# Statistics by column groups, a last scatter in two banks, and masks inside a norm: one change to a two-layer gated block on eight cores

## The chip, the cores and the metric

The kernel runs on the 8 cores of one Trainium2 chip, two dies of four cores each. Each core has five engines with instruction streams of their own: TensorE (PE; its weight loads are shown apart as PEld), VectorE (DVE), ScalarE (ACT), GpSimd (POOL) and SyncE (SP), which here only issues DMAs. Every core computes one of eight independent sequences, so there is no traffic between cores. The metric is the device time of the slowest core. Matrix products are written to PSUM, which has eight banks of 512 fp32 columns in each of 128 partitions; the code calls them `bank(0)` to `bank(7)`.

## The reference

Each core has x of 256 tokens by 256 columns and a context of the same shape. Four residual steps follow each other, and each begins with a layer norm of x:

```
x = x + tanh(g_xattn[0]) * L0_xattn(layernorm(x), ctx, ctx, mask)   # 16 heads of 16, key mask, q/k/v projections
x = x + tanh(g_ffn[0])   * L0_ffn(layernorm(x))                     # 8 experts, each takes its 64 best tokens
x = x + tanh(g_xattn[1]) * L1_xattn(layernorm(x), ctx, ctx)         # 16 heads of 16, causal, no projections
x = x + tanh(g_ffn[1])   * L1_ffn(layernorm(x))                     # shared SwiGLU + routed SwiGLU, top 2 of 8
def _layernorm(x): return (x - mean(x)) / sqrt(var(x) + 1e-5)
```

In the second attention q is the normalised x itself, without a projection, and its scores are scaled by 1/4. In the expert step, an expert's rows are multiplied by their gates and added back to the tokens they came from.

## The kernel before

A core holds its 256 tokens as two token tiles of 128 (`TT` = 2); `xs` is x, and stays in SBUF. All instructions are placed by hand: each engine's stream is written out in its own block, and streams meet at semaphores (`wait_ge`, `then_inc`). Within an engine the order is that of the code.

**Layer norms.** `moments(i)` on VectorE takes a `bn_stats` over the 256 columns of each token tile (line 486) and a `bn_aggr` of its six numbers to mean and variance (489), which raises `mv_ok`. GpSimd's `rstd(i)` adds eps (302) and raises to the power -1/2 (303). VectorE's `norm` (494) subtracts and multiplies. TensorE then transposes the result. In the norm of the second attention (i = 2) GpSimd's addition also carries a factor that puts the score scale into q. Norms 1, 2 and 3 lie between the four steps, where little else can run.

**Attention.** Heads come in four groups of four (`NG`, `GH`). Two heads (a pair) are scored at a time; VectorE takes row maxima (504, or 507 and 508 in the causal layer), TensorE turns them (841), VectorE adds them to q (514), and scores are taken again by key for ScalarE's exponentials (385). In the causal layer masks are added by a product of the identity with a triangle of -1e30, which opens each bank before its scores (777, 781). Values times probabilities (862) are copied (393, 519), turned (874), and added to x by VectorE in three parts (`OUT_PARTS`): the first holds head groups 0 and 1, the others one group each. A part is a reciprocal (527), a product (528) and an addition to `xs` (529). Between the parts VectorE waits for TensorE's transposes.

**Experts.** The eight experts run as four pairs and eight weight chunks (`CHUNKS`). TensorE multiplies gate and up (1045), turns the hidden values (1058) and multiplies down (1071). VectorE multiplies a pair's rows by their gates into a high and a low part (652, 654), and TensorE scatters both to the tokens with one-hot matrices (1079). All four pairs accumulate in bank 7 (`SCATTER`); after the last, one VectorE addition of 512 columns adds them to `xs` (673). The weight chunks come by SP's DMAs into rings of 4 (gate and up) and 5 (down) slots; from chunk 4 on each waits until TensorE has finished with its slot (270, 273).

**Fillers.** `keep_warm(n, b)` (752) issues n products of a zero tile into a free bank. They compute nothing that is used. In norm 2, three follow each of the signals that x is added, that the moments are there, and that the power is there.

**Into the second attention.** After the fillers, TensorE turns q in four groups (1122), writes the masks of the first four heads, and scores them. ScalarE copies the turned q to SBUF (372), behind a list of weight conversions (459): the last step's weights are split into a high part by ScalarE and a low part by GpSimd (355), in 14 pieces (`PIECES`), eight of `w2` and then six of the other three weights.

Of the kernel before, what the change touches and what calls it, by code (L numbers as in the profile page):

```python
# [10 lines left out]
ALU = mybir.AluOpType  # L11
# [50 lines left out]
GATHER, GATES = (5, 6), (3, 7)  # L62
HIDDEN_BANKS = ((4, 5), (6, 0))
# [31 lines left out]
def build_program(nc, x, ctxT, ctx, keys1, mask, bqk, vector, gates, wq, wk, wv, gate_up, down,  # L95
                  ws_in, w1s, ws_out, w2, out):
    with ExitStack() as keep:
# [40 lines left out]
        st = [sb(f"st{i}", [P, TT, 6]) for i in range(4)]  # L138
# [66 lines left out]
        dve_step, act_step, pool_step = sem("dve_step"), sem("act_step"), sem("pool_step")  # L205
# [28 lines left out]
        zeros_ok, pads_ok, bias_ok, x2_ok = sem("zeros_ok"), sem("pads_ok"), sem("bias_ok"), sem("x2_ok")  # L234

# [50 lines left out]
        def _(pool):  # L286
# [10 lines left out]
            chain = Chain(pool, pool_step)  # L297
# [52 lines left out]
            rstd(2, SCALE ** -2)  # L350
# [9 lines left out]
        def _(act):  # L360
# [4 lines left out]
            def take_q(layer, g):  # L365
                a = A[layer]
                act.wait_ge(a["q_ps"], g + 1)
                if layer == 0:
                    act.activation(q_t[:, g, :], place_of(Q_BANK[g]), ACT.Identity, bias=qk_bias[:, 0, g:g + 1], scale=SCALE)\  # L369
                       .then_inc(a["q_ok"], 1)  # L370
                else:
                    act.activation(q_t[:, g, :], place_of(TURNED_Q[g]), ACT.Copy).then_inc(a["q_ok"], 1)
# [17 lines left out]
            def take_values(layer, g):  # L390
                a = A[layer]
                act.wait_ge(a["pv_ps"], g + 1)
                act.activation(o_t[:, g, :], bank(VM)[:, 0:S], ACT.Copy).then_inc(a["ot_ok"], 1)

# [56 lines left out]
            for i, (raw, part_of) in enumerate(PIECES):  # L451
                if i == 0:
                    act.wait_ge(loaded["w2"], 16)
                    act.wait_ge(up_ps, CHUNKS - 3)
                elif i == NE1:
                    act.wait_ge(loaded["w1"], 48)
                    act.wait_ge(up_ps, CHUNKS)
                    act.wait_ge(down_ps, CHUNKS - 2)
                act.activation(part_of[HI], raw, ACT.Copy).then_inc(w_hi, 1)
            for g in range(NG):  # L460
                take_q(1, g)
            exponentials(1)
# [19 lines left out]
        def _(dve):  # L482
            chain = Chain(dve, dve_step)

            def moments(i):
                got = [chain.add(dve.bn_stats(st[i][:, t, :], xs[:, t, :])) for t in range(TT)]
# [70 lines left out]
            moments(0)  # L557
# [46 lines left out]
            moments(1)  # L604
# [52 lines left out]
            for j in range(CHUNKS):  # L657
# [15 lines left out]
            dve.tensor_tensor(xs[:], xs[:], bank(SCATTER).rearrange("p (t d) -> p t d", t=TT), ALU.add).then_inc(x2_ok, 1)  # L673
            dve.wait_ge(x2_ok, 1)


            moments(2)
# [14 lines left out]
            moments(3)  # L692
# [55 lines left out]
        def _(pe):  # L748
# [44 lines left out]
            def scores(layer, pairs, keyed, warm=0):  # L793
# [12 lines left out]
                for n in heads * layer:  # L806
                    for t in range(TT):
                        hide_later_keys(n, t)
# [157 lines left out]
            def warm_through_norm(layer, i):  # L966
# [3 lines left out]
                for ready, n in ((A[layer]["x_ok"], len(OUT_PARTS)), (mv_ok[i], TT), (rs_ok[i], 1)):  # L970
# [103 lines left out]

            def scatter(pair):
                for part in (HI, LO):
                    pe.wait_ge(y_ok, 2 * pair + part + 1)
                    for t in range(TT):
                        last = pe.matmul(bank(SCATTER)[:, t * D:(t + 1) * D], hot_t[:, t, pair, :], y_p[part][:, pair % 2, :],
                                         start=False, stop=(pair == NPAIR - 1 and part == LO), skip_group_check=True)  # L1080
# [32 lines left out]
            scatter(NPAIR - 1)  # L1113


            for ready, n in ((x2_ok, 1), (mv_ok[2], TT), (rs_ok[2], 1)):
                pe.wait_ge(ready, n)
                keep_warm(WARM, GATE[0])
            pe.wait_ge(A[1]["q_in"], TT)
            for g in range(NG):  # L1120
# [3 lines left out]
                last.then_inc(A[1]["q_ps"], 1)  # L1124
            pe.wait_ge(loaded["keys1"], 16 * GH)
            scores(1, (0, 1), ())
# [136 lines left out]
```

## Time and profile before

| | us |
|---|---|
| median of 3 runs | 171.86 (171.78 to 171.87) |
| the profiled execution, its own time | 172.16 |
| its span on the slowest core (core 0) | 170.4 |
| spans of the eight cores | 168.9 to 170.4 |
| busy, core 0: PE, DVE, ACT, POOL | 152.6, 76.6, 53.1, 28.5 |

The span runs from the first to the last instruction of a core; the time also holds what lies around it (1.76 us here). TensorE is busy 90% of the span, but fillers and products that wait inside the engine count as busy, so the share alone does not make it the bound. The stages on core 0 are the first attention until about 39 us, norm 1 until 42, the choice of tokens until 55, the experts until 114, norm 2 until 118, the second attention until 143, norm 3 until 146, and the last step.

### The profile page before, as it was taken

The numbers are of one execution on the slowest core, as the hardware profiler recorded it, in microseconds if no ns is written. First come the engines' busy times: TensorE is split into PE (matmuls) and PEld (weight loads), VectorE is DVE, ScalarE is ACT, GpSimd is POOL, SyncE is SP. The second block draws the span as 40 slices with busy tenths as digits, with TensorE's granted clock in tenths as the row PEclk, the third lists the DMA queues.
The fourth block names the chain that finished last, engine by engine and source line by source line (L and its number), as shares of the span: only waits on it lengthen the run. The fifth ranks groups of instructions, "written<-read, shape, count | busy, mean of one in ns | idle before, by whom it ended". The sixth has DMA issues, their size and how long they took to land.

```text
span 170.4 us, 2797 instructions; the slowest of 8 cores (168.9 to 170.4 us)
## 1 busy us (share of the span) xinstructions
PE 152.6 (90%) x1101; PEld 88.7 (52%) x1101; DVE 76.6 (45%) x199; ACT 53.1 (31%) x107; POOL 28.5 (17%) x49
## 2 busy tenths in 40 slices
PE   7998999878598999999999999969899887999991
PEld 2766565532333573353553543635576653598881
DVE  7549365355497421112112121152465635345983
ACT  3411443450500016022022022489135254335000
POOL 4590000002200000000000000006999300100000
PEclk9999999999959999999999999995999999999999
DMA  5499999999970039999999999920000000000000
GB/s 140 108 258 277 292 327 390 344 294 360 333 267 15 0 127 292 289 296 315 342 312 310 325 389 335 326 105 0 4 0 4 0 0 4 0 0 6 0 31 31
DMA packets 4336, 30.87 MB, mean 181 GB/s; under 512 B 666, under 2 KB 932, under 8 KB 2148
## 3 DMA queue, kind: packets, MB, share of 16 engines
q1 hardware_dynamic: 4304, 30.69, 55.7%
q8 instruction: 9, 0.15, 0.4%
q14 instruction: 3, 0.02, 0.1%
q10 hardware_dynamic: 20, 0.01, 0.0%
HBM read 30.43 MB, written 0.26 MB: 180 GB/s over the span
## 4 chain that ended last, share of the span: by engine, by line
PE 57%; DVE 20%; DMA 13%; issue 3%; ACT 3%; POOL 1%; POOLq 0%; DVEq 0%
DMA gu_s<-in_gate_up 13%; PE ps L1045 10%; PE ps L766 7%; PE ps L752 7%; DVE xn L738 5%; PE ps L1071 4%; PE ps L1177 4%; PE ps L773 3%; PE ps L905 2%; PE ps L862 2%; PE ps L894 2%; DVE top L622 2%; PE ps L1058 2%; PE ps L874 2%; PE ps L841 2%
## 5 line engine op out<-in xcount | busy, mean ns | idle before, releaser
L752 PE MATMUL ps<-zerosb 128*128 128x512 bf16 x88 | 28.3, 445 | 3.9 <-DVE zerosb L542 1.0
L1045 PE MATMUL ps<-gu_s,qk 128*64 128x512 f32 x128 | 30.6, 601 | 0.5 <-DMA gu_s<-in_gate_up 0.5
L385 ACT ACTIVATE probs<-ps 128x512 f32<-128x512 f32 (+1 forms) x32 | 15.2, 549 | 20.2 <-PE ps L773 20.2
L660 DVE TENSOR_TENSOR probs<-probs,ps 128x512 f32<-128x512 f32 x8 | 5.5, 688 | 32.3 <-PE ps L1045 30.9
L302 POOL TENSOR_SCALAR rs<-mv 128x2 f32<-128x2 f32 x4 | 0.8, 191 | 109.4 <-DVE mv L489 109.4
L752 PEld LDWEIGHTS ps<-zerosb 128*128 128x128 bf16 x88 | 8.3, 108 | 17.4 <-issue 4.0
L1045 PEld LDWEIGHTS ps<-gu_s,qk 128*64 128x64 f32 x128 | 8.4, 136 | 13.0 <-issue 11.4
L1071 PE MATMUL ps<-wd_s,probs 128*64 128x256 f32 x128 | 15.2, 381 | 0.0
L438 ACT ACTIVATE probs<-ps 128x512 f32<-128x512 f32 x8 | 4.8, 598 | 32.0 <-PE ps L1045 32.0
L355 POOL TENSOR_TENSOR w_lo<-w_s,w_hi 128x512 fp32r<-128x512 f32 x10 | 12.4, 1273 | 0.9 <-DVE q_nat L494 0.9
L1071 PEld LDWEIGHTS ps<-wd_s,probs 128*64 128x64 f32 x128 | 8.9, 137 | 6.3 <-issue 2.4
L504 DVE TENSOR_REDUCE minus_max<-ps 128x4 f32<-128x1024 f32 x8 | 9.7, 1223 | 4.6 <-PE ps L766 4.6
L766 PE MATMUL ps<-qk 32*128 32x256 f32 x64 | 7.9, 399 | 1.3 <-ACT qk L369 0.6
L773 PE MATMUL ps<-qk 32*128 32x256 f32 x64 | 7.7, 396 | 0.5 <-DVE qk L514 0.5
L862 PE MATMUL ps<-probs,v_aug 128*32 128x256 f32 (+1 forms) x128 | 7.7, 358 | 0.4 <-DVE qk L514 0.4
L738 DVE SCALAR_TENSOR_TENSOR xn<-ps,wd,xn 128x256 f32<-128x256 f32 x14 | 6.8, 484 | 0.9
L766 PEld LDWEIGHTS ps<-qk 32*128 32x128 f32 x64 | 4.9, 184 | 4.0 <-ACT qk L369 1.6
L514 DVE TENSOR_TENSOR qk<-qk,ps 128x256 f32<-128x256 f32 x8 | 3.4, 419 | 7.5 <-PE ps L841 7.5
L773 PE MATMUL ps<-qk,k_t 32*128 32x256 f32 (+1 forms) x64 | 6.5, 347 | 0.3 <-DVE qk L514 0.3
L766 PE MATMUL ps<-k_t,qk 32*128 32x128 f32 (+1 forms) x64 | 6.5, 348 | 0.2 <-DVE qk L514 0.2
L1058 PEld LDWEIGHTS ps<-ident,probs 128*128 128x128 f32 x32 | 3.4, 140 | 6.2 <-issue 4.9
L1156 PE MATMUL ps<-w_hi,hid_hi 128*128 128x512 f32 x16 | 6.2, 391 | 0.0
(210 smaller groups left out, 244.7 us busy)
## 6 DMA issues: line engine op xcount, KB each, us to landing
gu_s<-in_gate_up SPq DMA_DIRECT2D x8, 2048.0 KB, 17.6
wd_s<-in_down SPq DMA_DIRECT2D x8, 1024.0 KB, 20.0
w_s<-in_w SPq DMA_DIRECT2D x1, 2048.0 KB, 15.2
wsi_s<-in_ws_in SPq DMA_DIRECT2D x1, 512.0 KB, 10.4
w_s<-in_w1s SPq DMA_DIRECT2D x1, 512.0 KB, 11.1
xs<-in_x SPq DMA_DIRECT2D x1, 256.0 KB, 3.4
wk_s<-in_wk SPq DMA_DIRECT2D x1, 256.0 KB, 3.5
ctxT_s<-in_ctxT SPq DMA_DIRECT2D x1, 256.0 KB, 4.8
```

The costliest lines, as they stand in the source:

```text
L355: pool.tensor_tensor(part_of[LO], raw, part_of[HI], ALU.subtract).then_inc(w_lo, 1)
L385: act.activation(probs[g % 2][:, h, 0:width], bank(B_BANKS[layer][m])[:, 0:width], ACT.Exp).then_inc(a["p_ok"], 1)
L504: dve.tensor_reduce(m[:, :, h:h + 2, MAX_ROW], ps[:, b:b + 2, :].rearrange("p b (t k) -> p t b k", t=TT), AX, ALU.max, negate=True).then_i ...
L738: dve.scalar_tensor_tensor(out=acc[:, t, :], in0=bank(OUT_BANKS[t][e // 2])[:, e % 2 * D:(e % 2 + 1) * D], scalar=wd1[:, t, e:e + 1], in1= ...
L752: pe.matmul(bank(b).rearrange("p (a b) -> p a b", a=4), zerosb[:], bcast(zerosb[:], 1, 4), start=True, stop=True, skip_group_check=True)
L766: return pe.matmul(bank(n % GH)[:, k0:k1], q_t[j:j + HW, g, t * P:(t + 1) * P], k_t[layer][j:j + HW, g, 0:k1 - k0], start=(layer == 0), st ...
L773: return pe.matmul(bank(B_BANKS[layer][m])[:, t * S:t * S + S - lo], k_t[layer][j:j + HW, g, t * P:(t + 1) * P], q_t[j:j + HW, g, lo:S], s ...
L862: last = pe.matmul(bank(VM)[32 * hh:32 * hh + 32, lo:S], v_aug[layer][:, t, GH * g + hh, :], probs[g % 2][:, hh, t * S:t * S + S - lo], st ...
L1045: last = pe.matmul(bank(banks[j % 2])[64 * e:64 * e + 64, :], xin[:, d, 2 * pair + e, :], gu_s[j % GU_SLOTS][:, w, e, d, :], start=(d == 0 ...
L1058: last = pe.transpose(bank(HT[j % 2])[:, i * P:(i + 1) * P], h_s[:, j % 2, i * P:(i + 1) * P], ident[:])
L1071: last = pe.matmul(bank(DOWN)[64 * e:64 * e + 64, 0:D], hT_s[:, j % 2, i, 64 * e:64 * e + 64], wd_s[j % WD_SLOTS][:, e, i, :], start=(c == ...
L1177: last = pe.matmul(bank(HIDDEN_BANKS[i][k])[:, c * S:(c + 1) * S], w[a][:, d, lo:lo + P], xn3_p[b][:, d, :], start=(n == 0 and d == 0), st ...
```

## The change

Five things change.

1. The statistics of norms 1 and 3 are taken by head groups of 64 columns, as soon as an output part has added them: group 0 of both token tiles behind the first part, groups 1 and 2 behind the second, group 3 at the end. The aggregation reads 24 numbers of a tile instead of 6. Norms 0 and 2 keep one statistic over 256 columns.
2. The addition of eps moves from GpSimd to VectorE; `mv_ok` is raised once, behind it. The score scale leaves norm 2 and stands in ScalarE's copy of q.
3. Pairs 0 to 2 stay in bank 7 and are added to `xs` before the last down product is waited for. The last pair is scattered to banks 0 and 1, one for each token tile, with a signal for each; VectorE adds the tiles one after the other.
4. One filler stands ahead of the last scatter and two behind it. The masks of the first four heads are written once x is added, ahead of the other fillers.
5. q's groups 0 to 2 are turned ahead of the first scores and group 3 behind them; ScalarE copies q ahead of the last six weight pieces.

```diff
-            def rstd(i, factor=1.0):
-                pool.wait_ge(mv_ok[i], TT)
-                chain.then(pool.tensor_scalar(rs[i][:, 0, :], mv[i][:, :, 1], EPS, factor, ALU.add, ALU.mult))
+            def rstd(i):
+                pool.wait_ge(mv_ok[i], 1)
                 pool.tensor_tensor(rs[i][:, 1, :], rs[i][:, 0, :], half[:], ALU.pow).then_inc(rs_ok[i], 1)
...
-            for i, (raw, part_of) in enumerate(PIECES):
...
+            high_parts(0, NE1)
             for g in range(NG):
                 take_q(1, g)
+            high_parts(NE1, len(PIECES))
             exponentials(1)
...
+            def statistics(i, t, part=None):
+                src = xs[:, t, :] if part is None else xs[:, t, GH * W * part:GH * W * (part + 1)]
+                return chain.add(dve.bn_stats(st[i][:, t, part or 0, :], src))
+            def moments(i, got):
                 for t in range(TT):
                     dve.wait_ge(dve_step, got[t])
-                    dve.bn_aggr(mv[i][:, t, :], st[i][:, t, :]).then_inc(mv_ok[i], 1)
+                    chain.add(dve.bn_aggr(mv[i][:, t, :], st[i][:, t, :, :].rearrange("p g s -> p (g s)")))
+                dve.wait_ge(dve_step, chain.n)
+                dve.tensor_scalar(rs[i][:, 0, :], mv[i][:, :, 1], EPS, None, ALU.add).then_inc(mv_ok[i], 1)
...
             def attention_output(layer):
-                for g0, n in OUT_PARTS:
+                for part, (g0, n) in enumerate(OUT_PARTS):
                     add_output(layer, g0, n)
                     if g0 == 0:
                         take_values(layer, 2)
+                    if part < 2:
+                        dve.wait_ge(A[layer]["x_ok"], part + 1)
+                    for group in ((0,), (1, 2), ())[part]:
+                        for t in range(TT):
+                            statistics(2 * layer + 1, t, group)
...
+            dve.wait_ge(scat_ps, NPAIR - 1)
+            chain.add(dve.tensor_tensor(xs[:], xs[:], bank(SCATTER).rearrange("p (t d) -> p t d", t=TT), ALU.add))
             dve.wait_ge(down_ps, CHUNKS)
-            dve.wait_ge(scat_ps, NPAIR - 2)
             take_pair(NPAIR - 1)
-            dve.wait_ge(scat_ps, NPAIR)
-            dve.tensor_tensor(xs[:], xs[:], bank(SCATTER).rearrange("p (t d) -> p t d", t=TT), ALU.add).then_inc(x2_ok, 1)
+            dve.wait_ge(dve_step, chain.n)
+            for t in range(TT):
+                dve.wait_ge(scat_last, t + 1)
+                dve.tensor_tensor(xs[:, t, :], xs[:, t, :], bank(LAST_SCATTER[t])[:, 0:D], ALU.add).then_inc(x2_ok, 1)
...
-            scatter(NPAIR - 1)
-            for ready, n in ((x2_ok, 1), (mv_ok[2], TT), (rs_ok[2], 1)):
-                pe.wait_ge(ready, n)
-                keep_warm(WARM, GATE[0])
-            pe.wait_ge(A[1]["q_in"], TT)
-            for g in range(NG):
...
+            keep_warm(1, HT[0])
+            scatter_last()
...
+            keep_warm(2, HT[0])
+            for ready, n in ((x2_ok, TT), (mv_ok[2], 1), (rs_ok[2], 1)):
+                pe.wait_ge(ready, n)
+                if ready is x2_ok:
+                    for head in range(GH):
+                        for t in range(TT):
+                            hide_later_keys(head, t)
+                keep_warm(WARM, HT[0])
+            pe.wait_ge(A[1]["q_in"], TT)
+            for g in range(3):
+                turn_q(g)
             pe.wait_ge(loaded["keys1"], 16 * GH)
-            scores(1, (0, 1), ())
+            scores(1, (0, 1), (), masked=True)
+            turn_q(3)
             pe.wait_ge(A[1]["q_ok"], NG)
             keep_warm(3, 6)
```

TensorE from the last down products to the second attention's masks, before (`y_hi` and `y_lo` are the last pair's scaled rows, `zerosb` a filler, `q_nat` the normalised x, `causal_q` the masks):

```order
L1071 MATMUL ps<-wd_s,probs 64x256 x16
L1079 MATMUL ps<-y_hi,hot_t 128x256 x2
L1079 MATMUL ps<-y_lo,hot_t 128x256 x2
L752 MATMUL ps<-zerosb 128x512 x9
L1122 MATMUL ps<-ident,q_nat 128x128 x8
L777 MATMUL ps<-causal_q,identb 128x128 x8
L766 MATMUL ps<-k_t,qk 128x128 x4
L766 MATMUL ps<-k_t,qk 128x256 x4
L752 MATMUL ps<-zerosb 128x512 x3
L777 MATMUL ps<-causal_q,identb 128x128 x4
```

The same place in the change:

```order
L1091 MATMUL ps<-wd_s,probs 64x256 x16
L772 MATMUL ps<-zerosb 128x512
L1099 MATMUL ps<-y_hi,hot_t 128x256 x2
L1099 MATMUL ps<-y_lo,hot_t 128x256 x2
L772 MATMUL ps<-zerosb 128x512 x2
L797 MATMUL ps<-causal_q,identb 128x128 x8
L772 MATMUL ps<-zerosb 128x512 x9
L1148 MATMUL ps<-ident,q_nat 128x128 x6
L786 MATMUL ps<-k_t,qk 128x128 x4
L786 MATMUL ps<-k_t,qk 128x256 x4
L1148 MATMUL ps<-ident,q_nat 128x128 x2
L772 MATMUL ps<-zerosb 128x512 x3
```

The eight masks moved from between q's transposes and the scores to the time before the nine fillers, three fillers are new, and two of q's transposes moved behind the scores.

VectorE in the output of the second attention and norm 3, in the change (the first attention reads the same):

```order
L538 RECIPROCAL rden<-ps 128x2x8
L539 TENSOR_TENSOR o_nat<-ps,rden 128x2x128
L540 TENSOR_TENSOR xs<-xs,o_nat 128x2x128
L530 COPY o_t<-ps 128x256
L492 BN_STATS st<-xs 128x6 x2
L538 RECIPROCAL rden<-ps 128x2x4
L539 TENSOR_TENSOR o_nat<-ps,rden 128x2x64
L540 TENSOR_TENSOR xs<-xs,o_nat 128x2x64
L492 BN_STATS st<-xs 128x6 x4
L538 RECIPROCAL rden<-ps 128x2x4
L539 TENSOR_TENSOR o_nat<-ps,rden 128x2x64
L540 TENSOR_TENSOR xs<-xs,o_nat 128x2x64
```

The statistics between the parts are new; before, two statistics stood behind the third part alone, and two stand there still.

## Rows read from the trace of the kernel before

**Rows 1.** Spans and mean granted clocks (us from first to last instruction), two cores

```profile
core 0: 170.4 us, clock 0.980
...
core 6: 169.3 us, clock 0.988
```

**Rows 2.** Chain that ended last, core 0: start us, us, what

```profile
39.25 0.75 DVE st L486 x2
...
115.43 2.57 PE ps L752 x6
```

**Rows 3.** Busy time by stretch, core 0: stretch, length, engines, PEclk, DMA share, GB/s

```profile
113.00:114.00 1.00, 0.63 (x4) 0.30 (x2) 0.41 (x2) 1.00 (x4) 0.00 (x0) 1.00 0.11 43
114.00:115.00 1.00, 0.57 (x3) 0.21 (x3) 0.96 (x3) 1.00 (x4) 0.00 (x0) 1.00 0.01 2
...
116.00:117.00 1.00, 1.00 (x4) 0.24 (x3) 0.54 (x2) 1.00 (x3) 0.43 (x1) 0.50 0.00 0
```

**Rows 4.** The same view, core 0, norm 1

```profile
39.00:40.00 1.00, 0.73 (x3) 0.21 (x3) 0.97 (x4) 0.00 (x0) 0.00 (x0) 1.00 0.97 336
```

**Rows 5.** The same view, core 6, norm 2

```profile
116.00:117.00 1.00, 0.77 (x5) 0.21 (x3) 0.54 (x2) 1.00 (x3) 0.43 (x1) 1.00 0.00 0
```

**Rows 6.** Timeline, core 0: start, us, engine, line, operation, [idle before <-releaser]

```profile
36.41 0.21 DVE L527 RECIPROCAL rden<-ps 128x8 f32<-128x8 f32 x1 [0.53 <-PE ps L874]
...
38.36 0.21 DVE L527 RECIPROCAL rden<-ps 128x8 f32<-128x8 f32 x1 [1.08 <-PE ps L874]
...
39.92 0.30 DVE L489 BATCH_NORM_AGGREGATE mv<-st 128x2 f32<-128x6 f32 x2
...
40.30 0.19 POOL L302 TENSOR_SCALAR rs<-mv 128x2 f32<-128x2 f32 x1 [27.51 <-DVE mv L489]
40.58 0.72 POOL L303 TENSOR_TENSOR rs<-rs,half 128x2 f32<-128x2 f32 x1
```

**Rows 7.** Timeline, core 0, output of the second attention

```profile
141.37 0.29 DVE L529 TENSOR_TENSOR xs<-xs,o_nat 128x128 f32<-128x128 f32 x1
...
142.53 0.21 DVE L527 RECIPROCAL rden<-ps 128x8 f32<-128x8 f32 x1 [0.87 <-PE ps L874]
```

**Rows 8.** Groups of VectorE by shape: names, shapes, count | busy us, mean ns | idle

```profile
L486 DVE BATCH_NORM_STATS2 st<-xs 128x6 f32<-128x256 f32 x8 | 3.0, 418 | 0.1
...
L729 DVE TENSOR_SCALAR wd<-wd,tg 128x16 f32<-128x16 f32 x1 | 0.2, 235 | 0.0
```

**Rows 9.** Timeline, core 0, last pair

```profile
112.09 0.48 DVE L652 TENSOR_SCALAR y_hi<-ps,gate_of 128x256 fp32r<-128x256 f32 x1 [4.36 <-PE ps L1071]
...
113.14 0.50 PE L1079 MATMUL ps<-y_lo,hot_t 128*128 128x256 f32 x2
113.68 0.69 DVE L673 TENSOR_TENSOR xs<-xs,ps 128x512 f32<-128x512 f32 x1 [0.59 <-PE ps L1079]
```

**Rows 10.** Timeline, core 6, from q's transposes to the first exponentials

```profile
117.25 0.86 PEld L1122 LDWEIGHTS ps<-ident,q_nat 128*128 128x128 f32 x8 [0.44 <-DVE q_nat L494]
...
117.73 1.21 ACT L372 ACTIVATE qk<-ps 128x256 f32<-128x256 f32 x4 [0.17 <-PE ps L1122]
...
118.80 0.94 PE L766 MATMUL ps<-k_t,qk 32*128 32x128 f32 x16
...
119.67 0.82 PE L752 MATMUL ps<-zerosb 128*128 128x512 bf16 x3
...
120.97 0.38 PE L777 MATMUL ps<-causal_q,identb 128*128 128x128 bf16 x4 [0.48 <-DVE minus_max L508]
...
124.42 0.87 ACT L385 ACTIVATE probs<-ps 128x384 f32<-128x384 f32 x2 [5.48 <-PE ps L773]
```

**Rows 11.** Waits of the DMA queue: us in total, times, longest

```profile
SPq L270 <- PE ps L1045: 61.0, 4, 45.8
```

**Rows 12.** Groups of ScalarE by shape, as in rows 8

```profile
L459 ACT ACTIVATE w_hi<-w_s 128x512 fp32r<-128x512 f32 x10 | 5.4, 614 | 0.8 <-DMA w_s<-in_w 0.8
...
L372 ACT ACTIVATE qk<-ps 128x256 f32<-128x256 f32 x4 | 1.4, 382 | 0.2 <-PE ps L1122 0.2
```

More of the change, by code:

```diff
@@ L62 @@
 GATHER, GATES = (5, 6), (3, 7)
+LAST_SCATTER = (0, 1)
 HIDDEN_BANKS = ((4, 5), (6, 0))
@@ L137, in build_program @@
         xn3, xn3T = xn, xnT
-        st = [sb(f"st{i}", [P, TT, 6]) for i in range(4)]
+        st = [sb(f"st{i}", [P, TT, (1, NG)[i % 2], 6]) for i in range(4)]
         mv = [sb(f"mv{i}", [P, TT, 2]) for i in range(4)]
@@ L393, in take_values, with high_parts @@
                 act.activation(o_t[:, g, :], bank(VM)[:, 0:S], ACT.Copy).then_inc(a["ot_ok"], 1)
+            def high_parts(first, end):
+                for i in range(first, end):
+                    raw, part_of = PIECES[i]
+                    if i == 0:
+                        act.wait_ge(loaded["w2"], 16)
+                        act.wait_ge(up_ps, CHUNKS - 3)
+                    elif i == NE1:
+                        act.wait_ge(loaded["w1"], 48)
+                        act.wait_ge(up_ps, CHUNKS)
+                        act.wait_ge(down_ps, CHUNKS - 2)
+                    act.activation(part_of[HI], raw, ACT.Copy).then_inc(w_hi, 1)
             act.dma_start(maski[0:1, :], mask).then_inc(loaded["mask"], 16)
@@ L556, in _ @@
             dve.wait_ge(loaded["x"], 16)
-            moments(0)
+            moments(0, [statistics(0, t) for t in range(TT)])
             dve.wait_ge(loaded["mask"], 16)
@@ L601, in _ @@
             attention_output(0)
-            moments(1)
+            moments(1, [statistics(1, t, NG - 1) for t in range(TT)])
             norm(1, lambda t: xn2[:, t, :])
@@ L668, in _ @@
                     take_pair(pair)
+            dve.wait_ge(scat_ps, NPAIR - 1)
+            chain.add(dve.tensor_tensor(xs[:], xs[:], bank(SCATTER).rearrange("p (t d) -> p t d", t=TT), ALU.add))
             dve.wait_ge(down_ps, CHUNKS)
[L670 removed]
             take_pair(NPAIR - 1)
[L672 to L677 removed]
+            dve.wait_ge(dve_step, chain.n)
+            for t in range(TT):
+                dve.wait_ge(scat_last, t + 1)
+                dve.tensor_tensor(xs[:, t, :], xs[:, t, :], bank(LAST_SCATTER[t])[:, 0:D], ALU.add).then_inc(x2_ok, 1)
+            got = []
+            for t in range(TT):
+                dve.wait_ge(x2_ok, t + 1)
+                got.append(statistics(2, t))
+            moments(2, got)
             norm(2, lambda t: q_nat[:, t, :, 0:W])
@@ L691, in _ @@
             attention_output(1)
-            moments(3)
+            moments(3, [statistics(3, t, NG - 1) for t in range(TT)])
             norm(3, lambda t: xn3[:, t, :])
@@ L791, in bank_is_free, with scores @@
                         pe.wait_ge(A[layer]["mx_ok"], PAIRS - 1 + B_BANKS[layer][m] // 2)
-            def scores(layer, pairs, keyed, warm=0):
+            def scores(layer, pairs, keyed, warm=0, masked=False):
                 a = A[layer]
@@ L805, in scores @@
                     keep_warm(warm, B_BANKS[layer][keyed[0]])
-                for n in heads * layer:
+                for n in heads * (layer and not masked):
                     for t in range(TT):
@@ L969, in warm_through_norm @@
                 keep_warm(WARM, VM)
-                for ready, n in ((A[layer]["x_ok"], len(OUT_PARTS)), (mv_ok[i], TT), (rs_ok[i], 1)):
+                for ready, n in ((A[layer]["x_ok"], len(OUT_PARTS)), (mv_ok[i], 1), (rs_ok[i], 1)):
                     pe.wait_ge(ready, n)
@@ L1073, in go_down, with scatter_last @@
                 last.then_inc(down_ps, 1)
+            def scatter_last():
+                for part in (HI, LO):
+                    pe.wait_ge(y_ok, 2 * (NPAIR - 1) + part + 1)
+                    for t in range(TT):
+                        last = pe.matmul(bank(LAST_SCATTER[t])[:, 0:D], hot_t[:, t, NPAIR - 1, :], y_p[part][:, (NPAIR - 1) % 2, :],
+                                         start=(part == HI), stop=(part == LO))
+                        if part == LO:
+                            last.then_inc(scat_last, 1)
             def scatter(pair):
@@ L1079, in scatter @@
                         last = pe.matmul(bank(SCATTER)[:, t * D:(t + 1) * D], hot_t[:, t, pair, :], y_p[part][:, pair % 2, :],
-                                         start=False, stop=(pair == NPAIR - 1 and part == LO), skip_group_check=True)
+                                         start=False, stop=(pair == NPAIR - 2 and part == LO), skip_group_check=True)
                 last.then_inc(scat_ps, 1)
@@ L1124, in _ @@
                 last.then_inc(A[1]["q_ps"], 1)
+            keep_warm(2, HT[0])
[3 more added lines that the diff above has]
+                    for head in range(GH):
+                        for t in range(TT):
+                            hide_later_keys(head, t)
[3 more added lines that the diff above has]
+                turn_q(g)
             pe.wait_ge(loaded["keys1"], 16 * GH)
-            scores(1, (0, 1), ())
+            scores(1, (0, 1), (), masked=True)
+            turn_q(3)
             pe.wait_ge(A[1]["q_ok"], NG)
```

19 lines of the change are left out of this document (5 added, 14 removed).

## The prediction

> **What bounds the kernel now.** I read the cores first. Core 0 spans 170.4 us, core 6 169.3; the mean granted clock is at most 0.980 (core 0) on five cores and at least 0.988 (core 6) on three [rows 1]. The program is the same on all of them, so something slows TensorE on five.
>
> The chain of waits of core 0 says where to look. At each of the three inner norms it runs through VectorE's statistics (0.75 us for the pair at 39.25, and the same in the other two), and in the second it then holds six of the tensor engine's filler products for 2.57 us [rows 2]. Fillers should never bound anything. The table by stretch shows why they do: on core 0 the granted clock is 1.00 (2.4 GHz) until past 115 and 0.50 (1.2 GHz) from 116 [rows 3], so that a filler takes 0.43 us instead of some 0.22. Before the fall the engine was busy 0.63 and 0.57 of the two microseconds; in the norm after the first attention it was busy 0.73 of a microsecond like it and kept its clock [rows 3, 4]. Core 6 keeps 1.00 through the same microsecond [rows 5]. The addition of the scattered pairs starts at 113.68 on core 0 [rows 9], and the row reads the same on core 6, so the 1.1 us between their spans [rows 1] is the price of the fall and nothing else.
>
> **The change part by part.** The profiled execution took 172.16 us for a span of 170.4; I count against 172.16.
>
> *Statistics by column groups.* VectorE is idle between the output parts of an attention: 0.53 us before the second part's reciprocal, 1.08 before the third's [rows 6], 0.87 before the third's in the second attention [rows 7]. The change puts two statistics of 64 columns into the first gap and four into the second; two are left behind the last part. One over 256 columns takes 0.418 us [rows 8]. How a duration grows with columns is read from two additions: 128 columns 0.29 [rows 7], 512 columns 0.69 [rows 9], so 0.40/384 = 1.04 ns per column. A statistic of 64 columns is then 0.418 - 192 x 0.00104 = 0.22. The pair's second begins 0.33 after its first (0.75 - 0.42), so short ones begin 0.13 apart. Two take 0.35, four 0.61: both fit their gaps (0.53, 0.87) and cost nothing. The wait ahead of them is for VectorE's own addition, 0.03; behind it stand only the statistics and the next part's reciprocal, which TensorE's transposes release later anyway. The last two take 0.35 instead of 0.75: **-0.40** in each of two norms. From below: if they shrink not at all, nothing is saved here and the gaps overrun (third rival).
>
> The aggregation now reads 24 numbers instead of 6. It took 0.30 for two [rows 6]; 18 more numbers at 1.04 ns add 0.02 each, **+0.04**; if the time went up with the number of groups, from one to four, it would be +0.9. I stay near the first, since a 16-column operation costs 0.235 [rows 8] as against 0.29 for 128 [rows 7]: so few columns hardly matter.
>
> *The eps addition leaves GpSimd.* Before: aggregation ends 40.22, GpSimd's addition starts 40.30, its power 40.58, which is 0.36 after [rows 6]. After: 0.04 to VectorE's own wait, about 0.20 for a tiny operation there (at most 0.235 [rows 8]), 0.08 to GpSimd: 0.32. **-0.04**, between 0 and -0.1. The power itself (0.72 [rows 6]) stays on the path. So a norm behind an attention gains 0.40 - 0.04 + 0.04 = 0.40, twice 0.80. What is won at the first reaches the end: the DMA queue waits 61.0 us in all for the up products of TensorE before it may send the next chunk [rows 11], so the weight stream starts earlier by as much.
>
> The Trainium skill speaks against the split: "VectorE: DVE Perf Modes", section "The TRN2 errata", says that operations reading SBUF pay a fixed latency each, exposed between instructions, so that many small tiles pay it many times. By that rule the fixed 0.16 of an addition would stand between all of them, four statistics would cost 0.90 and the gap of 0.87 would overrun by 0.03, the last pair would save 0.30 instead of 0.40, and the forecast would be 0.2 us later. The pair in this trace overlaps (0.33 apart, 0.42 long), so I go by the trace.
>
> *Last pair in two banks.* The sum of the three earlier pairs (0.69) moves ahead of the last down products, where VectorE idles 4.36 us for them [rows 9]; free. Behind, one addition of 512 (0.69, starting 113.68 [rows 9]) becomes two of 256 columns, 0.42 each and 0.33 apart. The first token tile's low product is the first of the two that run 113.14 to 113.64 [rows 9], so its addition may start some 0.15 earlier, 113.53; the second ends 114.28; the first statistic starts at 114.19 instead of 114.40, the second ends at 114.94 instead of 115.15. With the eps move **-0.25 to -0.28**, take -0.28; bounds 0 and -0.4. The filler put ahead of the last scatter runs while VectorE scales the pair, and two more behind it while it adds.
>
> *The clock.* The same stretch gets three more fillers and eight mask products (four take 0.38 [rows 10], eight at most 0.76) where the engine idled. With them it is at least as busy as in the two other norms, whose clock stays at 1.00 [rows 4]. I take the fall as gone: **-1.1** on the core that ends last. At full clock three fillers take 0.65 and cost nothing: on core 6 it is q and not a filler that ends the wait of the transposes, with 0.44 us to spare on the weight loads [rows 10]. If the fall stays, 1.1 is not won (first rival); if it were worse than now I see no more than the mask products at half speed, some 0.4.
>
> The Trainium skill's page "TensorE: Matmul & The Clock Gate", Part 1, says that the monitor which sets the clock runs free and is not started by the kernel. The trace agrees: one program falls on five cores and holds on three [rows 1]. By that rule the same code may hold in one execution and fall in another, and the time would be 169.7 or the first rival's.
>
> *q and masks.* On core 6, at full clock: transposes start 117.25, the first q copy 117.73, scores 118.80, fillers 119.67, and the next masks 120.97, when VectorE's maxima allow it [rows 10]. From the transposes to the scores that is 1.55. After, six transposes (0.11 apart by the 0.86 of eight weight loads, 0.65) and no masks stand ahead; the scores wait for the first q copy: 0.48, a copy of 0.38 [rows 12], 0.08 for the signal, 0.95 together. Gain 0.60. But the last two transposes now follow the scores, and the three fillers wait for their copy: 0.87 (scores) + 0.48 + 0.38 + 0.07 = 1.80 after the scores' start, fillers 0.65 more, 2.45; before, the masks began 120.97 - 118.80 = 2.17 after. Back go 0.28 to 0.3. Net **-0.29**, bounds -0.6 (if the maxima still end last) and 0.
>
> On ScalarE the six later weight parts now stand between q and the exponentials. At 0.614 each at most [rows 12] they take 3.7 from about 1.8 after the scores' start, done at 5.5; the first exponential came at 124.42 - 118.80 = 5.6 [rows 10] and will come 0.3 later. Hidden, barely by this bound; GpSimd, which splits the same parts, has eight earlier ones to do first.
>
> Sum: 1.1 + 0.40 + 0.28 + 0.29 + 0.40 = 2.47; 172.16 - 2.47 = **169.7 us**. The profiled execution lies 0.3 above the median of 171.86. I do not take that off: with the fall gone the last core should be core 6, whose 169.3 has none of it, and 169.3 - 1.37 + 1.76 (what lies around the span) gives 169.7 as well.
>
> **The rivals.**
>
> 1. *The clock falls anyway*, on a core that ends late. For it: five cores of eight fell with the same instructions that three passed. Against it: both other norms, busier and with clock 1.00, and now more work in the two microseconds before. It costs the 1.1 again, and up to 0.4 for the mask products at half speed: 170.8 to 171.2, say **171.0**.
> 2. *The wait for the last q copy takes back the whole q gain*, or the weight parts push the exponentials. Spoken for by ScalarE's small margin. 169.7 + 0.29 to 0.6 = **170.0 to 170.3**.
> 3. *Slower: VectorE's statistics pay by instruction and by group, not by element.* Place: the gaps before the third output part. Four would take 3 x 0.33 + 0.42 = 1.41 and overrun 0.87 by 0.54 and 1.08 by 0.33; two take 0.75 and overrun 0.53 by 0.22 in each attention; nothing is saved behind, and an aggregation of four groups adds 0.9 in each. 0.76 + 0.55 + 1.8 = 3.1 lost, and 1.1 + 0.28 + 0.29 = 1.67 won: **173.6**. It bites as soon as four take more than 0.87. Against it: the slope of VectorE's additions.
> 4. *The change does not do what it says*: the gaps are filled, but the fall stays and the q gain and one norm's 0.40 are lost to waits, 172.16 - 0.40 - 0.28 = **171.5**, about no change.
>
> **How the numbers follow.** Forecast 0.68, first rival 0.14, second 0.09, third 0.05, fourth 0.04. What a measurement tells from no change is about 0.2%, 0.34 us; faster means under 171.5. Forecast, first and second are faster (0.91), the fourth about the same (0.04), the third slower (0.05). The likeliest case's own range is 169.2 to 170.2 by its bounds; with the second rival and the first's 171.0 the range is 169.0 to 171.1.
>
> **What would show it.** The granted clock near 115 to 119 is 1.00 on all cores; statistics of 64 columns near 0.22 us, with the third part's reciprocal still waiting for its transposes; the norms after the attentions 0.4 us shorter; transposes to scores 0.95, scores to next masks 2.45. A clock of 0.50 there, a reciprocal that follows a statistic at once, or an aggregation well over 0.2 us would make the prediction wrong.

## The result, and the profile after

The changed kernel takes 170.29 us (median of four runs, 169.93 to 170.92), the kernel before 171.82 beside it. By these two medians that is 1.53 us, or 0.9911; the ratio on record for the pair is 0.9888, 95% interval 0.9844 to 0.9932. In two later measurements the pair gave 0.9876 (0.9835 to 0.9917; medians 170.85 beside 172.87) and 0.9862 (0.9821 to 0.9902; 169.93 beside 172.77). The forecast of 169.7 against 171.86 is 0.9874. The time lies in the stated range of 169.0 to 171.1 and 0.6 above the forecast. That the total came so close is in part luck: one term was priced about 0.7 too high and another of 0.5 was left out, as the rest of this text shows. The profiled execution took 170.46.

Some executions grant some of the cores a lower clock for much of the span (0.81 in four of the traces): they are left out of all times, and of the first four runs (statistics, fillers, masks, VectorE's padding) too few were free of it, so that only the stretches of their other cores are read.

The spans of the cores after, where before they were 168.9 to 170.4 [rows 1]:

```profile
core: us from the first to the last instruction, mean granted TensorE clock
core 0: 168.5 us, clock 0.990
...
core 5: 166.5 us, clock 0.990
...
```

Seven cores now have a mean clock of 0.989 or more; core 2 has 0.980, from the choice of tokens (last section). But the spans differ by 2.0 us among themselves (cores 0 and 7 against core 5): more than the 1.5 before, with a cause other than the clock.

The stretches of rows 3 on core 0 (length, then busy times of PE, PEld, DVE, ACT and POOL, then the granted clock, DMA share and GB/s):

```profile
113.00:114.00 1.00, 0.87 (x5) 0.61 (x6) 0.55 (x2) 1.00 (x3) 0.00 (x0) 1.00 0.27 104
114.00:115.00 1.00, 0.65 (x5) 0.16 (x4) 0.87 (x3) 1.00 (x3) 0.00 (x0) 1.00 0.02 6
116.00:117.00 1.00, 1.00 (x5) 0.34 (x5) 0.23 (x1) 0.00 (x0) 0.69 (x1) 1.00 0.08 16
```

The clock stays at 1.00 (2.4 GHz) where it stood at 0.50 [rows 3], and it does on all eight cores from 110 to 124.

Norm 1 on core 0, which answers to rows 6 (start, length, engine, line, operation, idle before and its releaser):

```profile
38.88 0.61 DVE L492 BATCH_NORM_STATS2 st<-xs 128x6 f32<-128x64 f32 x4
39.93 0.21 DVE L538 RECIPROCAL rden<-ps 128x8 f32<-128x8 f32 x1 [0.44 <-PE ps L894]
...
40.50 0.29 DVE L540 TENSOR_TENSOR xs<-xs,o_nat 128x128 f32<-128x128 f32 x1
40.82 0.35 DVE L492 BATCH_NORM_STATS2 st<-xs 128x6 f32<-128x64 f32 x2
41.09 0.38 DVE L498 BATCH_NORM_AGGREGATE mv<-st 128x2 f32<-128x24 f32 x2
41.51 0.17 DVE L500 TENSOR_SCALAR rs<-mv 128x2 f32<-128x2 f32 x1
41.76 0.73 POOL L302 TENSOR_TENSOR rs<-rs,half 128x2 f32<-128x2 f32 x1 [28.37 <-DVE rs L500]
42.52 0.74 DVE L505 TENSOR_SCALAR xn<-xs,mv,rs 128x256 f32<-128x256 f32 x2 [0.85 <-POOL rs L302]
```

The four statistics take 0.61 and the third reciprocal still waits 0.44 for TensorE: they are hidden. From the end of the last addition (40.79) to xn are 1.73 us, against 2.12 before (39.21 to 41.33).

The chain of waits of core 0 through the last pair (start, length, what), which answers to rows 9:

```profile
113.11 0.51 PE ps L1099 x2
113.62 0.01 issue
113.64 0.40 PE ps L1099
114.04 0.03 issue
114.06 0.02 DVEq L691
114.09 0.04 issue
114.13 0.76 DVE xs L692 x2
```

Between the first tile's low product and the addition stands an instruction of VectorE's sequencer, the wait at L691. It comes back below.

From the last pair's scaling to q on core 0, before (its `y_hi` is in rows 9) and after:

```profile
116.46 0.73 DVE L494 TENSOR_SCALAR q_nat<-xs,mv,rs 128x256 f32<-128x256 f32 x2 [1.09 <-POOL rs L303]
```

```profile
112.58 0.48 DVE L668 TENSOR_SCALAR y_hi<-ps,gate_of 128x256 fp32r<-128x256 f32 x1 [3.77 <-PE ps L1091]
...
116.77 0.74 DVE L505 TENSOR_SCALAR q_nat<-xs,mv,rs 128x256 f32<-128x256 f32 x2 [0.81 <-POOL rs L302]
```

That is 4.37 before (112.09 to 116.46) and 4.19 after.

q on core 6, which answers to rows 10:

```profile
116.11 0.87 PE L1148 MATMUL ps<-ident,q_nat 128*128 128x128 f32 x6
116.59 0.94 ACT L371 ACTIVATE qk<-ps 128x256 f32<-128x256 f32 x3 [2.79 <-PE ps L1148]
117.11 0.94 PE L786 MATMUL ps<-k_t,qk 32*128 32x128 f32 x16
117.98 0.44 PE L1148 MATMUL ps<-ident,q_nat 128*128 128x128 f32 x2
...
118.90 0.82 PE L772 MATMUL ps<-zerosb 128*128 128x512 bf16 x3 [0.47 <-ACT qk L371]
119.56 0.39 PE L797 MATMUL ps<-causal_q,identb 128*128 128x128 bf16 x4
```

Transposes to scores take 1.00 (forecast 0.95) and scores to masks 2.45 (as forecast), and the fillers wait for the last q copy, as forecast.

Last, what was in nobody's sum. From norm 3's xn to the end of the span all eight cores took 24.87 to 25.07 us before and take 24.40 to 24.43 now. In the chain of core 0 before, ahead of VectorE's second multiplication of the hidden halves, stood:

```profile
154.50 0.03 issue
154.53 0.02 DVEq L700
154.55 0.41 issue
154.96 0.69 DVE hid L701
```

"Issue" is time in which the engine waits for nothing the profile shows. After, the same products end at 153.09 and the multiplication starts 0.11 later:

```profile
153.20 0.69 DVE L721 TENSOR_TENSOR hid<-hid,ps 128x512 f32<-128x512 f32 x1 [1.13 <-PE ps L1216]
```

TensorE's products before had ended at 154.50, 0.46 ahead. This pays 0.13 at VectorE's last operation (xn to its end 22.41, now 22.28, means of eight cores); a further 0.38 lies behind it, 2.46 to 2.64 before and 2.12 to 2.15 now. Most of that stands between GpSimd's last two semaphore instructions at the end of the program, which are 0.41 to 0.42 apart on all eight cores before and 0.07 to 0.08 now; their rows come with GpSimd's padding below.

### The profile page after: what moved, and what is told of

It reads as the page before. It is cut to its first block, busy times and chain, and to the rows that moved or that the text cites. A ratio compares the mean times of both kernels' runs of the same rounds, so it can differ in the third digit from the quotient of the medians.

```text
span 168.5 us, 2817 instructions; the slowest of 8 cores (166.5 to 168.5 us)
## 1 busy us (share of the span) xinstructions
PE 153.0 (91%) x1104; PEld 89.1 (53%) x1104; DVE 79.3 (47%) x217; ACT 53.0 (31%) x107; POOL 27.8 (16%) x45
## 4 chain that ended last, share of the span: by engine, by line
PE 77%; DVE 13%; ACT 3%; issue 3%; DMA 2%; ACTq 0%; DVEq 0%
PE ps L1065 16%; PE ps L1091 8%; PE ps L786 8%; PE ps L1195 7%; PE ps L772 6%; PE ps L1216 4%; PE ps L793 3%; PE ps L1078 3%; PE ps L914 3%; PE ps L882 2%; PE ps L925 2%; DVE top L638 2%; DMA bqk_s<-in_bqk 2%; PE ps L894 2%; PE ps L861 2%
## 5 line engine op out<-in xcount | busy, mean ns | idle before, releaser
L302 POOL TENSOR_TENSOR rs<-rs,half 128x2 f32<-128x2 f32 x4 | 2.8, 704 | 109.2 <-DVE rs L500 109.2
```

## The experiments

**Statistics alone.**

```diff
-            moments(1)
+            moments(1, [statistics(1, t, NG - 1) for t in range(TT)])
```

(with the two and four statistics behind the first two output parts, and the same for norm 3)

> The kernel before with one part of the change: the statistics of the norms behind the two attentions by column groups (two of 64 columns behind the first output part, four behind the second, two left). The eps addition stays on GpSimd, the last pair, the fillers and q stay as before. Theory (each part is worth what its stretch shows): last addition to xn 2.12 -> 1.70 in the first of these norms and 2.10 -> 1.68 in the third, so 0.85 in all, 171.8 -> 171.0; the clock still falls near 116 on some cores, as those instructions are unchanged. Rival (the later start of the fall, or the weight stream, takes part of it back): the norms are shorter by 0.4 each in the trace, and the time is 171.4 or more. Side question: the 0.41 us before VectorE's second product of the hidden halves (third norm's xn to the end 24.84 to 25.04) stays if it has its cause in data or waits, and may go or move if it hangs on how many instructions VectorE has had.

Norm 1 on core 2, the eps addition still on GpSimd (L302):

```profile
39.90 0.38 DVE L494 BATCH_NORM_AGGREGATE mv<-st 128x2 f32<-128x24 f32 x2
40.36 0.19 POOL L302 TENSOR_SCALAR rs<-mv 128x2 f32<-128x2 f32 x1 [27.54 <-DVE mv L494]
40.64 0.72 POOL L303 TENSOR_TENSOR rs<-rs,half 128x2 f32<-128x2 f32 x1
41.40 0.74 DVE L499 TENSOR_SCALAR xn<-xs,mv,rs 128x256 f32<-128x256 f32 x2 [1.12 <-POOL rs L303]
```

From the addition's end (39.59) to xn 1.81, not the 1.70 I expected: the pair saves 0.40, two aggregations of 24 numbers cost 0.08 (0.38, before 0.30 [rows 6]), so the statistics are worth 0.31 and the eps move the other 0.08 of the changed kernel's 0.39. The 0.41 ahead of the multiplication is gone here, with twelve more instructions on VectorE and nothing else new near it. One of four cores fell.

**Fillers alone, twice.**

```diff
+            keep_warm(1, HT[0])
             scatter(NPAIR - 1)
+            keep_warm(2, HT[0])
```

> The kernel before with only the three added fillers around the scatter of the last pair (one ahead, two behind). Theory (idle TensorE lets the clock fall, fillers are enough): granted clock 1.00 from 114 to 120 on all eight cores, 171.8 -> 170.8 (the 1.03 that the fall costs in the transposes, scores and fillers of the norm). Rival (the mask products in the norm are needed too): the clock still falls to 0.50 on some cores and the time stays at 171.6 to 171.9.

> The kernel before with only the three added fillers, once more, where the time can be read. Theory (the fall costs the 1.03 us that the stretch shows on the cores that fall, and these set the end): no fall on any of the eight cores, transposes to masks 3.72 on all of them, and the time 0.5 to 1.0 us under that of before (the start of a core, which spreads over 2.5 us, also decides which core is last, so that not all of 1.03 need show). Rival (the last core is last by its start, fall or no fall): no fall, and a time within 0.3 us of before.

No core fell: none of four, none of eight. The time of the second run is 0.998 of before (0.9945 to 1.0015), less gain than the first expectation and not told apart from nothing; the mean span of the cores is 0.35 us shorter (169.57 to 169.22). One core of the second run showed a wait that I had priced as hidden, ScalarE and TensorE of core 5:

```profile
111.63 4.27 ACT L459 ACTIVATE w_hi<-w_s 128x512 fp32r<-128x512 f32 x8 [1.71 <-DMA w_s<-in_w]
...
118.50 1.17 ACT L372 ACTIVATE qk<-ps 128x256 f32<-128x256 f32 x4
```

```profile
119.01 0.61 PE L777 MATMUL ps<-causal_q,identb 128*128 128x128 bf16 x8 [1.31 <-ACT qk L372]
```

A weight that landed late pushed all fourteen weight parts, and they the first q copy: transposes to scores took 2.94 instead of 1.54. It came again on cores 0 and 1 of the run with both paddings (3.10 and 2.67). In the changed kernel six of the parts stand behind q; transposes to scores read 1.00 on each of its cores.

**The changed kernel without its fillers**, the eight masks in the norm left.

```diff
-            keep_warm(1, HT[0])
             scatter_last()
-            keep_warm(2, HT[0])
```

> The changed kernel without its three added fillers; its eight mask products stay inside the norm. Theory (fillers decide the clock): the clock falls again near 114 to 117 on about half of the cores and the time is 170.3 + 0.7 to 1.0 = 171.0 to 171.3. Rival (the masks alone, some 0.8 us of work where the engine idled, are enough): clock 1.00 on all cores and 170.3, no difference from the changed kernel.

Two of six cores fell. Core 1:

```profile
114.00:115.00 1.00, 0.34 (x6) 0.34 (x7) 1.00 (x4) 0.96 (x2) 0.00 (x0) 1.00 0.00 0
115.00:116.00 1.00, 1.00 (x9) 0.53 (x6) 0.66 (x4) 0.00 (x0) 0.23 (x1) 0.64 0.00 0
116.00:117.00 1.00, 1.00 (x4) 0.30 (x2) 0.51 (x2) 0.00 (x0) 0.46 (x1) 0.50 0.00 0
```

There the fall cost 1.42 (y_hi to the second attention's masks 9.84, 8.42 on the cores that held), more than the 0.82 to 1.03 it cost in the kernel before (9.71 to 9.92 on five cores, 8.89 on three): the masks now run at half speed too. The masks alone are not enough; the fillers decide. Over all cores read, 18 of 40 fell in kernels without the fillers and 0 of 60 with them.

**Paddings.** Eighteen memsets of one column on VectorE, in the kernel before, while it idles ahead of the last down products:

```diff
+            for i in range(18):
+                dve.memset(pad[:, i:i + 1], 0.0)
             dve.wait_ge(down_ps, CHUNKS)
```

> The kernel before with 18 memsets of one column put on VectorE in its idle 4 us ahead of the last down products; nothing reads them. The change adds some 18 VectorE instructions ahead of the same place. Theory (the 0.41 us ahead of the second product of the hidden halves hangs on the place in VectorE's instruction stream): it goes, third xn to the end 24.84-25.04 -> 24.4, and 171.8 -> 171.4. Rival (it hangs on a wait or on the data, and in the changed kernel on something else that the change did): the gap and 171.8 stay. The memsets take under 2 us, so nothing else should move.

The gap is gone on all six cores read, here core 0, whose products ended at 152.73:

```profile
152.84 0.69 DVE L704 TENSOR_TENSOR hid<-hid,ps 128x512 f32<-128x512 f32 x1 [1.15 <-PE ps L1180]
```

xn to the end is 24.77 to 24.86, not 24.4: the expectation missed, because only 0.13 of the 0.51 hangs on that gap. The rest is behind VectorE's last operation, and stayed (2.49 to 2.57).

Then sixteen such memsets on GpSimd:

```diff
+            for i in range(16):
+                pool.memset(pad[:, i:i + 1], 0.0)
             rstd(2, SCALE ** -2)
```

> The kernel before with 16 memsets of one column put on GpSimd ahead of the second norm's reciprocal root, where it idles through the experts; nothing reads them. In the changed kernel the time from VectorE's last operation to the end of the span is 2.10 to 2.28, in the kernel before and in the ones whose GpSimd program is that of before 2.43 to 2.61; the difference stands between GpSimd's last two semaphore instructions (0.5 against 0.1 us apart). Theory (it hangs on how many instructions GpSimd has had, which the eps additions changed): 2.1 to 2.3 here, and the time 0.3 less than before. Rival (it hangs on the eps additions themselves, a semaphore less, or another engine): it stays at 2.43 to 2.61 and the time is that of before.

Now the other part moves: 2.13 to 2.31 behind the last operation on all eight cores, and the gap on VectorE is back at its old size. GpSimd's last two semaphore instructions (first and last start), in the kernel before and here, core 2:

```profile
L97 POOLq EVENT_SEMAPHORE  x2: 17/17/17, 169.4 to 169.8; - x2
```

```profile
L97 POOLq EVENT_SEMAPHORE  x2: 17/17/17, 169.3 to 169.4; - x2
```

The time did not show it (0.9999, 0.9973 to 1.0024). With both paddings:

> The kernel before with both paddings, 18 one-column memsets on VectorE and 16 on GpSimd, nothing else. Theory (two stalls that hang on the place in an engine's instruction stream, each of which one padding removed in its own run): normed tokens to VectorE's last operation 22.40 -> 22.28 and from there to the end of the span 2.5 -> 2.15, together 24.9 -> 24.43 as in the changed kernel, and 0.4 us off the time of before, if no other stall takes their place. Rival (a stall moved is not a stall removed: the paddings put one elsewhere on the path): the tail is 24.4, but the stretch from the first reciprocal to the normed tokens grows, and the time is that of before within 0.1.

Both stalls are gone (22.28, then 2.14 to 2.30; 24.41 to 24.58 in all), the ratio is 0.9963 (0.9934 to 0.9991; medians 171.62 and 172.77), and the mean span falls from 169.41 to 168.91: instructions that do nothing make this kernel faster by about as much as the tail says. The DMA view has a trace of them, kind "instruction", queue 14. In the kernel before one transfer of 8 KB falls into 154 to 157 on core 0, at 155.6, 0.7 behind the gap's end (0.65 to 0.70 on all eight cores). With VectorE's padding none does; it stands in 126 to 131 then (number, MB, share of 16 engines):

```profile
q14 instruction: 1, 0.01, 0.7%
```

```profile
q14 instruction: 1, 0.01, 0.4%
```

The second one of the kernel before comes behind its last instruction (171.2), and GpSimd's padding moves that one, to 118.1. So at these places an engine seems to go on into a further stretch of its program. That the stalls hang on the place in the stream is shown by the paddings. That an engine waits there for its instructions is not shown: the transfer recorded beside VectorE's gap starts only after the gap has ended, so it marks the place but cannot be what was waited for. What is waited for, and by what count an engine gets there, stays open.

**The last pair in one bank again.**

```diff
-                        last = pe.matmul(bank(LAST_SCATTER[t])[:, 0:D], hot_t[:, t, NPAIR - 1, :], ...
+                        last = pe.matmul(bank(LAST_SCATTER[0])[:, t * D:(t + 1) * D], hot_t[:, t, NPAIR - 1, :], ...
```

> The changed kernel with the last pair scattered into one bank again and added by one instruction of 512 columns instead of two of 256; the sum of the three earlier pairs still ahead of it, eps on VectorE. Theory (the split is worth what the stretch shows: additions 0.33 apart instead of one of 0.69 and the statistic 0.2 earlier): from y_hi to the normed q 4.19 -> 4.32 to 4.35, +0.15. Rival (the end of the second low product sets both, and only the eps move gains): 4.19 to 4.23.

y_hi to q is 4.39 to 4.40, above what I expected and no better than before (4.37 to 4.39). The chain of core 1 says why:

```profile
112.10 0.52 PE ps L1098 x2
112.62 0.03 issue
112.65 0.05 DVEq L690
112.70 0.04 issue
112.75 0.70 DVE xs L691
```

The addition now waits for two things, TensorE and VectorE's own early addition. The second wait is an instruction of its own, and the addition starts 0.13 behind TensorE's end.

**q's fillers earlier.**

```diff
-            pe.wait_ge(A[1]["q_ok"], NG)
-            keep_warm(3, 6)
+            pe.wait_ge(A[1]["q_ok"], 1)
+            keep_warm(3, TURNED_Q[0])
             scores(1, (2,), ())
+            pe.wait_ge(A[1]["q_ok"], NG)
```

> The changed kernel with the three fillers behind the first scores put into the bank of the first q group: they wait for the first q copy instead of the last, and the wait for the last copy stands behind the masks and scores of the third pair, ahead of the first turned maxima. Theory (in the changed kernel the wait for the last q copy ends last between scores and masks, 2.44 us): scores to next masks 2.44 -> 2.17, as in the kernel before, where VectorE's maxima end it; transposes to scores stays 1.00; the time falls by up to 0.27 if what follows keeps the lead (masks to the first reciprocal of the second attention 15.96). Rival (the lead is taken back behind: the last q copy, or ScalarE's six weight parts ahead of the first exponential, end last): the masks come 0.27 earlier, masks to first reciprocal grows by as much, and the time is the changed kernel's.

Scores to masks 2.16 to 2.17 on all cores, transposes to scores 1.00, masks to the first reciprocal still 15.96. On core 6 the masks now wait for VectorE's maxima, as before the change:

```profile
118.90 0.81 PE L772 MATMUL ps<-zerosb 128*128 128x512 bf16 x3
119.92 0.38 PE L797 MATMUL ps<-causal_q,identb 128*128 128x128 bf16 x4 [0.21 <-DVE minus_max L519]
```

The lead is kept: first reciprocal to the end of the span 132.39 (median of the cores), the changed kernel 132.63 beside it. 170.36 us, 0.9857 (0.9824 to 0.9891).

**The changed kernel again, and a version with both repairs.**

> The changed kernel once more, for the spread. Theory (the fall is gone, and what is left between cores is the start): granted clock 1.00 from 114 to 120 on every core that is not throttled throughout; first reciprocal of the first attention spread over 1.5 to 2.5 us between cores as in all kernels so far (33.9 to 36.5), span of a core = that + 132.55 within 0.3. Rival (the eps addition on VectorE makes the start later): the first reciprocal is later than in the kernel before on most cores, by 0.1 or more. Time 170.3 within 0.6 where no core is throttled.

> The changed kernel beside the other two of this job, as the measure for them: time 170.2 to 171.2, first reciprocal of the first attention to end of span 132.5 to 132.6 on cores without a late transfer.

The first took 170.85 us (median of five executions, 170.15 to 171.64), the second 169.93 (169.34 to 170.74). No fall on sixteen cores. The first reciprocal of the first attention comes between 33.9 and 36.5 us in the seven traces with the start of before (mean 34.80 over 56 cores) and between 33.8 and 36.0 in the seven with the new start (mean 34.79): the eps move does not delay it, and the spread belongs to both. From there to the end of the span fifteen of the sixteen cores take 132.5 to 132.9; core 1 of the first takes 134.3, where TensorE waits 1.4 for a weight chunk that lands late.

The last version also moves VectorE's wait for its own addition ahead of the last pair's scaling:

```diff
+            dve.wait_ge(dve_step, chain.n)
             dve.wait_ge(down_ps, CHUNKS)
             take_pair(NPAIR - 1)
-            dve.wait_ge(dve_step, chain.n)
```

> The changed kernel with the early fillers of the run before last (they wait for the first q copy) and with VectorE's wait for its own early addition put ahead of the last pair's scaling, so that the first of the two last additions waits for TensorE alone. Theory (in the changed kernel the wait for two semaphores is an instruction of its own on VectorE, and the addition starts 0.065 us behind it): low product to first addition 0.49 -> 0.43, y_hi to the normed q 4.19 -> 4.13; scores to masks 2.17; both lead to the end, 0.33 under the changed kernel on a core with the same start, first reciprocal to end of span 132.55-132.6 -> 132.25. Rival (the addition waits for TensorE's product, not for the instruction): 0.49 and 4.19 stay, and only 0.27 is won.

y_hi to q is 4.12 on all cores, low product to addition 0.43, on core 2:

```profile
112.84 0.51 PE L1099 MATMUL ps<-y_lo,hot_t 128*128 128x256 f32 x2
...
113.27 0.75 DVE L692 TENSOR_TENSOR xs<-xs,ps 128x256 f32<-128x256 f32 x2 [0.48 <-PE ps L1099]
```

First reciprocal to end is 132.26 (median of the cores), the changed kernel beside it 132.56. The mean span is 167.0 against 167.3, but the time 170.06 against 169.93 (0.9866, 0.9825 to 0.9908, and 0.9862): 0.3 us on every core is less than what the start of the last core varies by. So the version is better core by core, and not shown to be faster.

## Why the prediction came out as it did

- *Statistics* (-0.40 in each of two norms): confirmed, 0.39 and 0.40. They are 0.35 for a pair and 0.61 for four, and hidden in the gaps. What the first norm wins is still there at the last pair, as reckoned: first reciprocal to `y_hi` is 76.96 to 77.00 before and 76.56 to 76.63 after on the cores without a late chunk or an early fall. Inside the term two errors cancel: the aggregation cost 0.08 instead of 0.04, and the eps move gained 0.08 instead of 0.04. The Trainium skill's "VectorE: DVE Perf Modes" ("The TRN2 errata") has many small operations pay a fixed latency many times; the prediction took the 0.16 of an addition for it and got an estimate of 0.90 for four, and the trace has 0.61. The table of that section, 58 cycles and one per column at 0.96 GHz, gives as an estimate 0.13 from start to start for 64 columns and 0.33 for 256, and the trace agrees (0.13 to 0.14, and 0.33 to 0.34). So the size that the prediction gave the rule was off, and its doubt of the rule was not borne out.
- *Last pair* (-0.28): mis-sized, 0.18 (4.37 to 4.19). The step that failed is the addition's start 0.15 earlier. It is 0.05 earlier (0.49 behind the low products instead of 0.54), since the wait for VectorE's own early addition, which I had not counted as an instruction, stands in between; moving it gave 0.07 more, and the last 0.03 stays open. The rest holds: pair of additions 0.75, eps 0.08.
- *Clock* (-1.1): the mechanism was right, the term mis-sized. All of it was taken off one profiled execution, where the last core had fallen. A fall cost 0.82 to 1.03, and 18 of 40 cores fall, so a core gains some 0.4 on average; the fillers alone took 0.35 off the mean span. That cores 0 and 6 stood level at 113.68 was chance: core 0's first reciprocal came 0.55 earlier (34.37, 34.92), and a late weight chunk, for which TensorE waited 0.5, held it up behind that (first reciprocal to `y_hi` 77.72, 77.16). Core 1 fell too, and yet its span is no longer than that of core 6, which held (169.2, 169.3). The split of five and three on record should have warned against charging the whole price. The Trainium skill's "TensorE: Matmul & The Clock Gate", Part 1, has the monitor run free of the kernel, and the traces agree: cores 0, 1, 2, 3 and 7 fell in one execution, 0, 5 and 6 in another with the same TensorE program (GpSimd's padding).
- *q and masks* (-0.29): confirmed, 3.44 instead of 3.72 from transposes to masks, with 1.00 and 2.44 for 0.95 and 2.45. That the weight parts are hidden was right of the changed kernel; that before they cost nothing was not, on cores with a late weight.
- *Missing*: the tail, -0.51, two stalls that the padding runs tie to the place in the instruction streams of VectorE and GpSimd (18 instructions more, 4 fewer). And the start: after the change a core's span is its first reciprocal plus some 132.6 where no weight chunk is late, and the first varies by 1.9 us in the profiled execution and by 2.6 over all traces. That core 6 should be last took one draw of it for a fixed number; it spans 167.1, cores 0 and 7 168.5.

By stretches a core gains 0.39 + 0.18 + 0.28 + 0.40 + 0.51 = 1.76, and 18/40 x 0.95 = 0.43 for the clock: 2.19. The mean spans of undisturbed cores say 2.15 (169.41 to 167.26) and 2.23 (170.02 to 167.79). The forecast was 2.47 from the profiled 172.16: about 0.7 too much for the clock and 0.1 for the last pair, with 0.51 left out. That these errors nearly cancel is luck. None of the rivals happened: no fall, no overrun, q's gain kept in part as reckoned.

## To carry over

Where cores start at different times and the clock falls on some of them, price a term on the mean core and then ask which core is last; one profiled execution shows one draw. A wait for two semaphores costs an instruction: put the one that is long satisfied further up (0.07 us here). Before a gap named "issue" is explained or tuned, shift the engine's stream by some idle instructions and look whether it stays.

## What had not been expected of the hardware

A stall of 0.41 us on VectorE and one of some 0.33 on GpSimd (0.41 between two instructions instead of 0.08) stood at the same place on all eight cores, vanished with 18 and 16 idle instructions, and a transfer of 8 KB of instructions moved with each. The fall near 45 to 52 us in the choice of tokens, which the changed kernel keeps on seven cores of eight, costs nothing while VectorE chooses: from the first top choice to the gather are 9.39 to 9.40 us on the core that holds its clock and on those that fall. It does cost where it begins well ahead of the choice: on cores 2 and 4, at 44.9 and 45.0, norm 1's xn to the first top choice takes 4.99 instead of 4.78, and these two cores need 132.7 from the first reciprocal to the end, the others 132.5 to 132.6.
